# The second image's theta projected in split products in periods 7 to 35, parked in DRAM, and loaded over the first image's

## The diff under test

The second image's theta strips (800 columns each) are projected in periods 7, 11, ..., 35, each ahead of step 4, in three float32r products from a split of x and of the weight. The split weights get a place of their own. ScalarE and GpSimd make the split of x in the two periods before. The finished high and low strips go to a DRAM tensor, and after the last scores of tile 49 they are loaded over the first image's theta. The middle now runs period 50 as any other, interleaves the products of tile 49 and the scores of tile 51 with outputs 0 to 4, and puts outputs 5 to 7 behind them. The warm-up matmuls at the start are 9 of 128 columns in place of 512 and 384, and the last image's strips are stored in two halves. The diff is cut: the declarations of semaphores, the renumbering of the stage buffers and blank lines are left out.

```diff
...
     assert [j for steps in CHUNK_STEPS for j in steps] == list(range(STEPS))
     PROJ_AT = 4
     RECIP_AT = 3
-    WARM = (512, 384)
+    WARM = 9
     GROUP = 4
     GROUPS = B * TILES // GROUP + 1
     assert GROUP == 4 and TILES % GROUP == 2
...
         late = sb("late", [P, BLOCKS - SECOND, KC, HALF], f32, over=probs_hi_at)
         late_lo = sb("late_lo", [P, BLOCKS - SECOND, KC, HALF], f32r, over=probs_hi_at)
         block_hi = sb("block_hi", [P, SLOTS, KC, HALF], f32r, over=probs_hi_at + (BLOCKS - SECOND) * BLOCK_BYTES)
-        w_theta_hi = sb("w_theta_hi", [P, KC, CI], f32r, over=y_sum_at + PAIR * 4)
-        w_theta_lo = sb("w_theta_lo", [P, KC, CI], f32r, over=y_sum_at + (PAIR + KC * CI) * 4)
+        w_theta_hi = sb("w_theta_hi", [P, KC, CI], f32r)
+        w_theta_lo = sb("w_theta_lo", [P, KC, CI], f32r)
+        next_weight = (w_theta_hi, w_theta_lo)
+        next_split = sb("next_split", [P, STAGES, KC, HALF], f32r, over=stage_at)
+        next_theta = [sb(f"next_theta{i}", [CI, STRIP], f32r, over=stage_at + (4 + i) * BLOCK_BYTES) for i in range(2)]
+        kept = nc.dram_tensor("kept_theta", [2, CI, N], f32, kind="Internal").ap()
         tail_scores = sb("tail_scores", [P, N - TAIL_HI], f32, over=stage_at)
         tail_lo = sb("tail_lo", [P, N - TAIL_HI], f32r, over=stage_at)
         assert (N - TAIL_HI) * 4 <= STAGES * BLOCK_BYTES
...
             return side_use(j, o) if b == 0 else STRIPS + len(HEAD_SCORES) + SIDE_USES + j - CLOSE_FROM
         assert side_use(SIDE_FROM, 0) % 2 == 0
+        NEXT_AT = tuple(range(7, 7 + 4 * STRIPS, 4))
         def strips_before_step(j):
             return sum(i * STRIP < end(j) for i in range(STRIPS))
...
         def walk(theta, project, score, products, output, close, invert):
             def period(T):
                 for j in range(STEPS):
+                    if j == PROJ_AT and T in NEXT_AT:
+                        theta(1, NEXT_AT.index(T))
                     if j == PROJ_AT and T + 1 <= LAST and T + 1 == first_of(group_of(T + 1)):
                         project(group_of(T + 1))
                     if j == RECIP_AT:
...
             project(1)
             score(1, 6)
             close(1)
-            for T in range(2, TILES):
+            for T in range(2, TILES + 1):
                 period(T)
-            U = TILES - 2
-            for j in range(4):
+            U = TILES - 1
+            for j in range(STEPS):
+                if j == RECIP_AT:
+                    invert(U + 1)
                 products(U, j)
-            invert(U + 1)
-            theta(1, 0)
-            theta(1, 1)
-            products(U, 4)
-            theta(1, 2)
-            theta(1, 3)
-            products(U, 5)
-            products(U, 6)
-            for i in range(4, STRIPS):
-                theta(1, i)
-            for j in range(2):
-                products(U + 1, j)
-                score(TILES, j)
-            for j in range(2, STEPS):
-                output(0, j - 2, 0)
-                products(U + 1, j)
-                output(0, j - 2, 1)
-                score(TILES, j)
-            close(TILES)
-            for j in range(STEPS):
-                if j == 3:
-                    invert(TILES)
-                if j < 6:
-                    output(0, 5 + j // 2, j % 2)
-                score(TILES + 1, j)
-            close(TILES + 1)
+                if j >= 2:
+                    output(0, j - 2, 0)
+                score(U + 2, j)
+                if j >= 2:
+                    output(0, j - 2, 1)
+            close(U + 2)
+            for i in range(STEPS - 2, STRIPS):
+                for o in range(HB):
+                    output(0, i, o)
             for T in range(TILES + 2, LAST):
                 period(T)
...
                 s = u % STAGES
                 sp.dma_start(stage[:, s, :, :], xf[b, :, :, i * HALF:(i + 1) * HALF]).then_inc(stage_in[s], 16)
-            def load_theta(i):
-                u = theta_stage(i)
-                if u == 0:
+            def load_next(s):
+                if s == 0:
                     sp.wait_ge(pair_filled, projection(0) + 1)
-                if u < STAGES:
-                    sp.wait_ge(head_filled, u // 2 + 1)
+                    sp.wait_ge(head_filled, STAGES // 2)
                 else:
-                    sp.wait_ge(pair_filled, theta_use((u - STAGES) // 2) + 1)
-                load_stage(1, i, u)
+                    sp.wait_ge(pair_filled, theta_use(s - 1) + 1)
+                for h in range(2):
+                    at = s * STRIP + h * HALF
+                    sp.dma_start(stage[:, h, :, :], xf[1, :, :, at:at + HALF]).then_inc(next_in, 16)
+            def keep_next(s):
+                sp.wait_ge(pair_drained, theta_use(s) + 1)
+                for i in range(2):
+                    sp.dma_start(kept[i, :, s * STRIP:(s + 1) * STRIP], next_theta[i][:, :].bitcast(f32)).then_inc(next_out, 16)
+            def load_theta(j):
+                if j == 0:
+                    sp.wait_ge(next_out, 32 * STRIPS)
+                _, filled, _, n = scores_of(TILES - 1, j)
+                sp.wait_ge(filled, n + 1)
+                for i, into in enumerate((theta_hi, theta_lo)):
+                    sp.dma_start(into[:, start(j):end(j)].bitcast(f32), kept[i, :, start(j):end(j)]).then_inc(theta_in[j], 16)
             def load_residual(i):
                 u = output_stage(i)
                 if stores_before(u):
                     sp.wait_ge(stage_out[u % STAGES], stores_before(u))
-                else:
-                    sp.wait_ge(pair_filled, theta_use((u - STAGES) // 2) + 1)
+                elif i == 0:
+                    sp.wait_ge(next_out, 32 * STRIPS)
                 load_stage(0, i, u)
             def load_side(j):
...
                     for o in range(HB):
                         _, _, drained, n = output_of(B - 1, j, o)
                         sp.wait_ge(drained, n + 1)
-                    sp.dma_start(outf[B - 1, :, :, j * STRIP:(j + 1) * STRIP], residual[j][:, :, :]
-                                 ).then_inc(residual_out, 16)
+                        sp.dma_start(outf[B - 1, :, o, j * STRIP:(j + 1) * STRIP], residual[j][:, o, :]
+                                     ).then_inc(residual_out, 16)
             sp.dma_start(w_theta[:, :, :], theta_wT.rearrange("(k p) c -> p k c", p=P)).then_inc(theta_weights_in, 16)
             for i in range(4):
...
             load_group(1)
             sp.dma_start(w_out[:, :], out_wT).then_inc(output_weights_in, 16)
             sp.dma_start(bias_out[:, :], out_b).then_inc(output_weights_in, 16)
-            for i in range(STAGES):
-                load_theta(i)
-            for G in range(2, group_of(TILES) + 2):
-                load_group(G)
-            load_side(SIDE_STRIPS[0])
-            for i in range(STAGES, BLOCKS):
-                load_theta(i)
+            load_next(0)
+            load_group(2)
+            for s in range(STRIPS):
+                load_group(s + 3)
+                keep_next(s)
+                if s + 1 < STRIPS:
+                    load_next(s + 1)
             for i in range(STAGES):
                 load_residual(i)
+            for G in range(STRIPS + 3, group_of(TILES) + 1):
+                load_group(G)
+            for j in range(PROJ_AT):
+                load_theta(j)
+            load_group(group_of(TILES) + 1)
+            for j in range(PROJ_AT, STEPS):
+                load_theta(j)
+            load_side(SIDE_STRIPS[0])
             output_first()
             for G in range(group_of(TILES) + 2, GROUPS):
                 load_group(G)
...
                          residual[j][:, 1, HALF:HALF + HALF // 2]).then_inc(residual_out, 16)
             sp.wait_ge(final_out, 16)
             sp.wait_ge(side_out, 64)
-            sp.wait_ge(residual_out, 16 * (STRIPS + 2))
+            sp.wait_ge(residual_out, 16 * (HB * (STRIPS - 1) + 3))
             for s in range(STAGES):
                 u = STAGE_END + (s - STAGE_END) % STAGES
...
                     pe.wait_ge(head_drained, strips_before_step(j))
                 if T == TILES:
-                    pe.wait_ge(pair_drained, theta_use((end(j) - 1) // STRIP) + 1)
+                    pe.wait_ge(theta_in[j], 32)
                 lo, hi = phi_lo[G % 2][:, within(T)], phi_hi[G % 2][:, within(T)]
                 of_lo, of_hi = theta_lo[:, start(j):end(j)], theta_hi[:, start(j):end(j)]
                 parts = ((lo, of_hi), (hi, of_lo), (hi, of_hi))
...
                 else:
                     into, signal = halves[theta_use(j) % 2], pair_filled
                     await_pair(theta_use(j))
-                if b == 0 and j >= SPLIT_FROM:
+                if b == 1:
+                    theta_next(j, into).then_inc(signal, 1)
+                    return
+                if j >= SPLIT_FROM:
                     theta_split(j, into).then_inc(signal, 1)
                     return
                 for h in range(2):
```

(120 more changed lines are left out.)

## The computation

```python
g_x = _proj(x, w['g'], b['g'])            # (b, N, 128)
theta_x = _proj(x, w['theta'], b['theta'])  # (b, N, 128)
phi_x = _proj(x, w['phi'], b['phi'])      # (b, 128, N)
f = jnp.einsum('bnc,bcm->bnm', theta_x, phi_x)
f_div_C = jax.nn.softmax(f, axis=1)       # over n
y = jnp.einsum('bnm,bmc->bnc', f_div_C, g_x)
out = _proj(y, w['W'], b['W']) + x
```

## Where the time went without the edit

| what | value |
|---|---|
| median of 3 runs | 1880.38 us (1879.65 to 1880.48) |
| profiled execution: time, span | 1880.86 us, 1879.1 us |
| TensorE, VectorE, GpSimd, ScalarE busy | 1870.7, 1650.5, 1592.1, 1323.4 us |
| granted TensorE clock | 1.00 |
| chain that ended last | TensorE 98%, DMA 1% |
| VectorE drain of 1024 columns, mean | 1.11 us |
| side load, side store: 400 KB, issue to landing | 4.7 us, 5.2 us |

### Profiler output for the unedited kernel

One profiled execution on the slowest core, in us unless ns is written; L12 is line 12 of the kernel. 1 busy time (PEld: TensorE's weight loads), 2 busy tenths in 40 slices (PEclk: granted clock), 3 DMA queues, 4 the chain that ended last, 5 costly groups with the idle time before them and its releaser, 6 DMA issues.

```text
span 1879.1 us, 23625 instructions
## 1 busy us (share of the span) xinstructions
PE 1870.7 (100%) x8691; PEld 1557.5 (83%) x8691; DVE 1650.5 (88%) x2481; ACT 1323.4 (70%) x902; POOL 1592.1 (85%) x555
## 2 busy tenths in 40 slices
PE   9999999999999999999999999999999999999998
PEld 7888888888888888888788888888888888888886
DVE  6988988988989889889688988988988988988987
ACT  5877777767777677677547767767767767777773
POOL 3989889889889889889668988988988888889887
PEclk9999999999999999999999999999999999999999
DMA  6000000000000000000560000000000000000007
GB/s 216 12 12 12 1 12 2 11 12 1 12 12 1 12 12 1 12 12 1 169 210 12 1 12 12 1 12 12 1 12 12 1 12 12 1 12 6 1 1 280
DMA packets 30513, 54.27 MB, mean 29 GB/s; under 512 B 2240, under 2 KB 20288, under 8 KB 30400
## 3 DMA queue, kind: packets, MB, share of 16 engines
q1 hardware_dynamic: 30112, 52.66, 8.4%
q10 hardware_dynamic: 288, 0.10, 0.0%
HBM read 39.65 MB, written 13.11 MB: 28 GB/s over the span
## 4 chain that ended last, share of the span: by engine, by line
PE 98%; DMA 1%; DVE 0%; issue 0%; SPq 0%; DVEq 0%
PE y_pair L689 46%; PE pair L689 45%; PE pair L708 2%; PE pair L704 2%; PE pair L849 1%; PE pair L759 1%; PE y_pair L849 0%; PE y_pair L864 0%; DMA out_dram<-side 0%; DMA out_dram<-stage 0%; PE pair L738 0%; DMA side<-in_x_dram 0%; PE pair L765 0%; PE y_pair L870 0%; DVE scores L1222 0%; PE y_pair L879 0%
## 5 line engine op out<-in xcount | busy, mean ns | idle before, releaser
L1081 POOL TENSOR_TENSOR probs_lo<-scores,probs_hi 128x2048 fp32r<-128x2048 f32 (+2 forms) x398 | 1439.1, 3638 | 220.8 <-ACT probs_hi L902 220.7
L1222 DVE TENSOR_SCALAR_CACHE_REDUCE scores<-pair 128x1024 f32<-128x1024 f32 (+1 forms) x692 | 767.9, 1110 | 77.3 <-PE pair L689 2.2
L1234 DVE TENSOR_TENSOR y_sum<-y_pair,y_sum 128x1024 f32<-128x1024 f32 (+1 forms) x682 | 757.8, 1111 | 55.4 <-PE y_pair L689 5.4
L902 ACT ACTIVATE probs_hi<-scores 128x2048 fp32r<-128x2048 f32 (+2 forms) x398 | 607.4, 1528 | 261.6 <-PE y_pair L689 258.0
L945 ACT ACTIVATE scores<-scores,neg_max 128x6400 f32<-128x6400 f32 x99 | 560.2, 5658 | 57.5 <-DVE neg_max L1242 57.5
L689 PE MATMUL pair<-theta_hi,phi_lo 128*128 128x512 f32 (+1 forms) x1293 | 396.7, 382 | 0.5 <-DVE scores L1222 0.3
L689 PE MATMUL pair<-theta_lo,phi_hi 128*128 128x512 f32 (+1 forms) x1293 | 395.8, 381 | 0.0
L689 PE MATMUL pair<-theta_hi,phi_hi 128*128 128x512 f32 (+1 forms) x1293 | 395.6, 381 | 0.0
L689 PE MATMUL y_pair<-probs_hi,g_lo 128*128 128x512 f32 (+1 forms) x1277 | 395.3, 385 | 0.0
L689 PE MATMUL y_pair<-probs_lo,g_hi 128*128 128x512 f32 (+1 forms) x1283 | 393.0, 381 | 0.0
L689 PE MATMUL y_pair<-probs_hi,g_hi 128*128 128x512 f32 (+1 forms) x1277 | 391.6, 382 | 0.0
(11 more groups left out here) (150 smaller groups left out, 731.8 us busy)
## 6 DMA issues: line engine op xcount, KB each, us to landing
stage<-in_x_dram SPq DMA_DIRECT2D x34, 400.0 KB, 4.0
x_group<-in_x_dram SPq DMA_DIRECT2D x24, 512.0 KB, 3.6
residual<-in_x_dram SPq DMA_DIRECT2D x8, 800.0 KB, 11.2
out_dram<-residual SPq DMA_DIRECT2D x7, 800.0 KB, 4.3
out_dram<-stage SPq DMA_DIRECT2D x12, 400.0 KB, 6.0
early<-in_x_dram SPq DMA_DIRECT2D x8, 400.0 KB, 8.0
side<-in_x_dram SPq DMA_DIRECT2D x4, 400.0 KB, 4.7
out_dram<-side SPq DMA_DIRECT2D x4, 400.0 KB, 5.2
```

Of the source, the lines that this page charges most:

```text
L902: nc.scalar.activation(probs_hi_of(U, first, last), scores_part(U, first, last), ACT.Copy).then_inc(hi_ready, 1)
L1081: nc.gpsimd.tensor_tensor(probs_lo_of(U, first, last), scores_part(U, first, last), probs_hi_of(U, first, last).bitcast(f32), ALU.subtract ...
L1222: nc.vector.tensor_scalar(scores_part(T, start(j), end(j)), made[:, 0:end(j) - start(j)], 0.0, None, ALU.add, ALU.max, accum_out=step_max[ ...
L1234: added = nc.vector.tensor_tensor(columns_of(y_sum, j), products_of, columns_of(y_sum, j), ALU.add)
```

## On the chip

The edit cost 1.4% of the run time.

The changed kernel takes 1906.6 us (1905.58 to 1907.34, 4 runs) against 1880.2 us before: 26.4 us more, a ratio of 1.014 with an interval of 1.0123 to 1.0158.

The account below looks back on a forecast made before the run. The prediction took TensorE, busy over the whole span, to bound the kernel. It summed 1880.4 - 4 (work saved) + 22 (eight holds) + 5 (middle) = 1903 us, range 1895 to 1910.

Parts of the forecast that it names:

- The work saved: On TensorE, split theta products replace full-precision ones: 3 us saved, about 1 us more for leaving the full-precision blocks.
- The eight holds: At each theta strip, ScalarE's late rounding holds the PSUM pair and VectorE: 2.7 us a strip, 22 us in all.
- The middle: Between the images, the first output's wait and the side buffer's store and reload: 5 us more.
- the first output's wait on GpSimd's low part: In the middle, GpSimd begins the y splits only after the last tile's low parts, 7.4 us late: 3 us.
- the side buffer: In the middle, its store and reload (5.2 + 4.7 us) while outputs follow closely: 2 us more.
- The start and the tail: Changes at the two ends of the kernel: taken as nothing.
- The rival: Eight holds absorbed by slack as VectorE catches up inside the period, middle costs nothing: 1876 us; chance of faster 0.07.

## Review

### Why the prediction was right in its cause, and which size it missed

The forecast was 1903 us (1895 to 1910), slower; measured were 1906.6 us. The main cause of the loss is the place of the new theta rounding in ScalarE's order, behind a rounding that waits for a product which TensorE makes only after the strip. With that one call moved ahead the kernel took 1883.69 us, 22.9 us less, where the whole loss was 26.4 us.

**The work saved.** The prediction took 3 us for split products in place of full-precision ones and 1 us for leaving the full-precision blocks. In the trace after, a strip of 12 matmuls takes 2.17 us (681.99 to 684.16), 17.4 us for eight. Before, the three full-precision blocks took 5.07, 5.07 and 10.44 us, 20.6 in all, so 3.2 us are saved. The last of them and the product behind it, in TensorE's timeline before:

```profile
924.14 10.91 PE L849 MATMUL pair<-stage,w_theta 128*128 128x400 f32 x32
934.58 0.93 PE L689 MATMUL y_pair<-probs_hi,g_lo 128*128 128x512 f32 x2
```

The first pair of matmuls behind each of these blocks took 0.77 us until the next pair began, where 0.46 is usual: 0.9 us for the three.

**The eight holds.** It forecast that the strip's PSUM pair would be drained 5.4 us behind the strip's end, where TensorE wants it at 4.1, and that TensorE would lose 2.7 us by the next period's start. The trace has 5.4 (684.16 to 689.6) and 2.8. By its working 1.3 of the 2.7 us are the wait for the pair, and the rest are drains that VectorE owes, because it takes the strip's drain first. With VectorE draining step 4's product and score ahead of the strip, and ScalarE unchanged, the kernel took 1896.11 us: 10.5 us of the cost went, and TensorE's wait for the strip stayed at 10.0 us. The Trainium skill, "DVE: scalar operands, raw-bit mode, write accounting and state across instructions", section "Flops that outlive an instruction", states that VectorE's queue is one in-order queue; VectorE's 5.12 us of idle time with a full product buffer in front of it agrees.

**The middle was mis-sized.** Two of its parts were named and given 5 us: 3 for the first output's wait on GpSimd's low part, and 2 for the side buffer. The first measured 1.6 us: GpSimd ended the last tile's low parts 7.4 us behind the period's start (969.1 against 961.7), as forecast, but TensorE wanted the y split only at 7.6 us (969.3), not at about 6, because the product of step 2 now stands ahead of the first output. The second was too small by far: 4.2 us of waiting and then 2.2 us of matmuls at half the clock, 6.4 together, which the prediction took for 2. The term that failed is "The side buffer is stored and reloaded (5.2 + 4.7 us) while the outputs now follow closely: 2 us more". It held no cost for the clock, and its 9.9 us of turnaround were short. From the store's issue to VectorE's start on the reloaded buffer 11.5 us passed (992.83 to 1004.29), and the store was issued 2.2 us after VectorE had finished with the buffer (990.62), as SyncE's program puts two loads of x (991.33, 1.46 us) ahead of it. With the reload left out VectorE began that drain at 1000.08 in place of 1004.29, the kernel took 1899.98 us, 6.6 us less, and the clock stayed at 1.00. Small waits for VectorE's output drains (0.9 and 0.5 us) were not named at all. In sum the middle's waits and slow clock cost 1.6 + 6.4 + 1.4 = 9.4 us, 4.4 more than the 5 of the forecast.

**The start and the tail** were taken as nothing, and that was short too. The first score began at 15.11 us against 15.38, 0.3 us earlier. From the last matmul to the end of the span 5.0 us passed against 6.7 before, and 4.1 to 4.2 us in the four other kernels with the new tail. These are single executions and no run changed the tail by itself, so 1.7 to 2.6 us are what the traces show, and which of its edits gave them stays open. The middle cost 4.4 us more than forecast and the ends gave back 2.0 us that the forecast had left out, so it came nearer than its terms did, and that part is luck.

**The account in the traces.** Between the first score and the last matmul the changed kernel took 27.9 us more than the kernel before. The terms give 22.4 + 9.4 - 3.2 - 0.9 - 0.3 (a wait in the middle before, now gone) = 27.4 us. The two ends take off 0.3 and 1.7 us, which makes the span's 26.0 us more.

**The rival.** The way to the other side, holds absorbed by slack, did not happen: VectorE caught up only in the next period, after TensorE had lost its time. With both faults taken away (the call moved, the last side reload left out) the kernel took 1877.3 us, 2.4 us under the kernel before, ratio 0.9989 (0.9979 to 0.9998). This is about what the idea itself is worth here while 3.0 us of waits are left in the middle; that kernel adds the wrong x to one strip, so to have these 2.4 us another place for its x would be needed. In its trace the span is 4.5 us shorter than before, 0.5 at the start, 1.4 in between and 2.6 at the tail, so most of what is left of the gain comes from the ends. The medians are nearer to each other, as the profiled execution of the kernel before is 1.1 us above its median and this one 0.5 us below.

### What to carry to other kernels

Where a new piece of work is put into a pipeline whose engines each keep their own order, look for the call just ahead of it on every engine, and ask whether that call waits for something the producer makes only later. Here one call at the wrong side of another cost 22.9 us, over five times the 4.1 us that the cheaper arithmetic saved. When outputs or loads are packed closer, check the turnaround of each reused buffer against the new distance between its uses: the time until the store is issued, its landing, and the load's landing (2.2, 6.4 and 5.0 us here). Where the gap leaves TensorE idle for some us, count the slow clock behind it too.

### What the runs showed of the hardware

A wait of 4.2 us on TensorE cost more than 4.2 us. In the changed kernel the granted clock was still 1.00 for the first 1.8 us of the wait, fell to 0.53 on average in the rest of it and was 0.50 over the next 4.4 us, 2.2 us lost. In the kernel with the rounding moved, a wait of 4.24 us at the same place kept the clock at 1.00 for 3.6 us, and was followed by only 3.4 us of slow matmuls (8 of them, to 985.98, where 8 take 1.8), 1.6 us lost:

```profile
982.58 1.19 PE L710 MATMUL y_pair<-probs_hi,g_lo 128*128 128x512 f32 x2 [4.24 <-issue]
```

So the price varies between runs of the same wait. In the theta periods, with waits of 1.2 us, the clock stayed at 1.00. The Trainium skill, "TensorE: Matmul & The Clock Gate", section "Part 1: The HAM clock gate", states that an idle array falls to half rate, 1.2 GHz, and comes back to 2.4 GHz once it has been busy; the traces agree with both levels.

One reading of the profile is worth keeping: the wait that was longest was put down to "issue", and its true releaser, a reload by DMA, showed only in VectorE's row at the same time.
